# Key norms taken from the diagonal of K K^T on VectorE, one decay product placed behind the v taps, and a later lane load

## The chip, the cores and the metric

The kernel runs on one core of one Trainium2 chip. The metric is the device time of one execution in microseconds. TensorE, VectorE, ScalarE and GpSimd compute; SyncE (SP) issues DMAs, and so does ScalarE's queue. All five run their own instruction streams in order and meet through semaphores.

## The reference

One layer: a gated delta-rule attention block with a residual, and a mixture-of-experts block with a residual. The change touches only the first. What matters of it:

```python
mixed = silu(conv4(concat([q, k, v])))          # causal convolution with 4 taps per channel
q, k = l2norm(q), l2norm(k)                     # x * rsqrt(sum(x * x) + 1e-6), 16 heads of 128
beta, g = sigmoid(b), -exp(A_log) * softplus(a + dt_bias)
def step(state, ts):                            # over 256 positions, 8 sequences, 32 value heads
    state = state * g_t
    delta = b_t * (v_t - k_t @ state)
    state = state + outer(k_t, delta)
    return state, q_t @ state
core = core * rsqrt(mean(core * core) + 1e-6) * (1 + norm_w) * silu(z)
out = core @ W_out.T
```

## The kernel before

The recurrence is computed in chunks of 128 positions. For every key head and sequence the kernel needs products K K^T and Q K^T, multiplied by a decay matrix (`AB`), and the inverse of a unit triangular 128 x 128 matrix made of the same product. The inverse is built from 32 x 32 diagonal blocks, which GpSimd inverts, and from matmuls on TensorE.

The work is a stream of 64 items: `NPASS` = 16 key heads (`n`), each with four groups (`s`) of two sequences. A call of `slot(it)` on each engine works on several items at once: the recurrence of `it` (phases 0 to 7), the end of `before` = `it.at(-1)`, the v projection of `i1`, the K K^T and decay products of `i2`, and the q/k projection of `i3`. The order of the work is the order in which each engine's `slot` lists its calls; nothing else schedules it. On TensorE a slot begins with `phase0(it, 0)`.

The round of an item's diagonal blocks runs over two slots. In the slot in which the item is `i2`:

- TensorE's `step1(i2, bi)` writes K K^T and Q K^T of one sequence (batch `bi`) into banks 2 and 3.
- VectorE's `decayed(i2, bi)` multiplies them by the decays `E` into `AB` (two `tensor_tensor`, L1019) and signals `a_ab`. The decays come from ScalarE's `decays(i2, bi)`: exponentials of the gates (`GB`, `GM`) with the bias `biasJ`, which holds the gate of the position less the logarithm of the sum of squares of k. So the key norm is divided out inside the exponential.
- SP's `blocks_out(i2)` waits for both products (`a_ab`) and stores the 32 x 32 diagonal blocks to `a_blocks` (four DMAs, L348).
- ScalarE's `lanes_in(i2)` waits until they have landed and loads them, spread over the partitions, into `AL` (one DMA of 512 KB, L762).
- GpSimd's `invert(i2)` works on them with 62 small operations (L1225, L1229).

In the next slot, where the item is `i1`, SP's `inverses_in(i1)` stores the inverse to `x_blocks` (L359) and, when it has landed, reloads it into `Y` (four DMAs, L367). On SP this stands behind `blocks_out` of the item that is `i2` in that slot. VectorE's `diagonal_blocks(i1)` waits for `Y` and transposes it into `X` (L1108). The slot after begins on TensorE with `phase0(it, 0)`, which reads `X` (L521).

The norms: ScalarE squares q and k (`square_kq`), TensorE sums the squares over partitions with one-column matmuls against ones (`kq_sums`, L462, at the end of a slot), and ScalarE's `norms(i2)` at the start of the next slot takes the logarithm of both, the norm of k (`nk`) and the inverse norm of q (`rq`). VectorE's `bias_j(i2)` makes `biasJ`.

Other names: `taps_kq(i3, ct)` and `taps_v(i1, vt)` are VectorE's three older taps of the convolution (three chained `scalar_tensor_tensor`, L1024), each behind ScalarE's `tap_kq` (L773) or `tap_v` (L800), which copies the bank with the newest tap. `scaled_v` (L1062) makes `R0`, `take_r1` (L1071) `R1`. `gated` (L1081) multiplies by the gate ahead of TensorE's `project_out` (L614). `add_output` is L1090, `add_squares` L1098.

Of the kernel before, what the change touches and what calls it, by code (L numbers as in the profile page):

```python
# [14 lines left out]
ALU = mybir.AluOpType  # L15
# [3 lines left out]
P = 128  # L19
NB, S, D = 8, 256, 256  # L20
T = NB * S
NT = T // P
# [76 lines left out]
def block_kernel(nc, x, Wkq, Wv, Wz, Wo, cwkq, cwv, Wba, dt_bias, A_log, norm_w, Wg, W1, W3, W2, sw1, sw3, sw2,  # L99
                 out, g_dram, xd_dram, oe_dram, a_dram, x_dram):  # L100
    with ExitStack() as ctx:
        def sb(name, shape, dt=F32):
            return ctx.enter_context(nc.sbuf_tensor(name, shape, dt))
# [51 lines left out]
        rq = sb("rq", [P, NT])  # L155
        biasJ = sb("biasJ", [P, 2, NT])
        ssO = sb("ssO", [P, NT])
# [52 lines left out]
        kq_si = Signal(sem("kq_si"), 2)  # L210
        kq_sq = Signal(sem("kq_sq"), 2)
        kq_ss = Signal(sem("kq_ss"), 1)
# [10 lines left out]
        b_rq = Signal(sem("b_rq"), 1)  # L223
        b_bias = Signal(sem("b_bias"), 1)
        g_mask = Signal(sem("g_mask"), 2)
        e_ex = Signal(sem("e_ex"), 8)
        a_pe = Signal(sem("a_pe"), 2)
        a_ab = Signal(sem("a_ab"), 4)
        l_st = Signal(sem("l_st"), 16 * NQ)
# [52 lines left out]
        with nc.Block() as block:  # L282
# [3 lines left out]
            def _(sp):  # L286
# [51 lines left out]
                def blocks_out(it):  # L338
                    if not it.live:
                        return  # L340
                    r = it.s % 2
                    wait(sp, l_in, it.at(-1), 16)
                    seen()
                    wait(sp, a_ab, it, 4)
# [52 lines left out]
            def _(pe):  # L397
# [105 lines left out]
                def step1(it, bi):  # L503
                    if not it.live:
                        return
                    b = 2 * (it.s % 2) + bi
                    wait(pe, kq_si, it, 2)
                    wait(pe, a_ab, it, 2 * bi)
                    mm(bank[2][:, :], KQ[:, b, 1, 0:P], KQ[:, b, :, :].rearrange("p a t -> p (a t)"),  # L509
                       start=True, stop=True)  # L510
                    mm(bank[3][:, 0:S], KQ[:, b, 1, P:S], KQ[:, b, :, P:S], start=True, stop=True)\  # L511
                        .then_inc(a_pe.sem, 1)

                def phase0(it, bi):
                    if not it.live:
                        return
                    wait(pe, y_dg, it, 3)
                    wait(pe, a_ab, it, 4)
# [144 lines left out]
            def _(act):  # L663
# [53 lines left out]

                def norms(it):
# [3 lines left out]
                    wait(act, b_bias, it.at(-4), 1)  # L722
                    wait(act, kq_ss, it, 1)
                    a(lns[:, :, s4], bank[0][:, 0:8].rearrange("p (a t) -> p a t", a=2), ACT.Ln, bias=epsb[:, 1:2])\
                        .then_inc(b_ln.sem, 1)
                    wait(act, b_ln, it, 1)
                    wait(act, r_1, it.at(-4), 2)
                    a(nk[:, s4], lns[:, 1, s4], ACT.Exp, scale=0.5).then_inc(b_nk.sem, 1)
                    a(rq[:, s4], lns[:, 0, s4], ACT.Exp, scale=-0.5).then_inc(b_rq.sem, 1)

                def decays(it, bi):
                    if not it.live:
                        return
                    wait(act, b_bias, it, 1)
                    wait(act, g_mask, it, 2)
                    wait(act, a_ab, it.at(-1), 2 * bi + 2)
                    t = 4 * it.s + 2 * bi
                    for v in range(2):
                        a(E[:, bi, v, 0:S], GB[:, it.s % 2, 2 * bi + v, :], ACT.Exp, bias=biasJ[:, v, t:t + 1])\
                            .then_inc(e_ex.sem, 1)  # L740
                        a(E[:, bi, v, S:3 * P], GM[:, 2 * bi + v, :], ACT.Exp, bias=biasJ[:, v, t + 1:t + 2])\
                            .then_inc(e_ex.sem, 1)
# [21 lines left out]
                def tap_kq(it, ct):  # L764
                    if not it.live:
                        return
                    if ct == 0:
                        wait(act, t_kq, it.n, 1)
                        wait(act, kq_ss, it, 0)
                    else:  # L770
                        wait(act, kq_si, it, 1)
# [11 lines left out]

                def square_kq(it, ct):
                    if not it.live:
                        return
                    wait(act, kq_si, it, ct + 1)
                    wait(act, kq_ss, it, 0)
                    b = 2 * (it.s % 2)
                    o = junk[:, :].rearrange("p (b t) -> p b t", b=2) if ct == 0 else cbuf[:, 0, :, :]  # L790
                    a(o, KQ[:, b:b + 2, ct, :], ACT.Square).then_inc(kq_sq.sem, 1)

# [138 lines left out]
            def _(dve):  # L931
# [62 lines left out]

                def bias_j(it):
                    if not it.live:
                        return
                    s4 = slice(4 * it.s, 4 * it.s + 4)
                    wait(dve, e_ex, it.at(-4), 8)
                    if isinstance(it.n, int) and (it.n, it.s) == (0, 0):  # L1000
                        dve.wait_ge(s_tg, 1)
                    wait(dve, b_ln, it, 1)
                    tg = TG[:, s4, bass.ds(2 * it.n, 2)].rearrange("p t v -> p v t")
                    v_.tensor_tensor(biasJ[:, :, s4], tg, lns[:, 1, s4].unsqueeze(1).to_broadcast([P, 2, 4]),
                                     ALU.subtract).then_inc(b_bias.sem, 1)

                def decayed(it, bi):
                    if not it.live:
                        return
                    b = batch(it, bi)  # L1010
                    wait(dve, ph7, it.at(-4), 2)
# [98 lines left out]
                def slot(it):  # L1110
                    before, i1, i2, i3 = it.at(-1), it.at(1), it.at(2), it.at(3)
                    bias_j(i2)
                    gated(before, 0)
# [558 lines left out]
```

## Time and the profile before

| | |
|---|---|
| time, median of 3 runs | 2473.86 us (2470.72 to 2474.07) |
| the profiled execution: its time | 2465.47 us |
| its span, first to last instruction | 2463.7 us |
| TensorE busy | 2218.4 us (90%) |
| TensorE weight loads busy | 1703.3 us (69%) |
| VectorE busy | 1407.1 us (57%) |
| ScalarE busy | 1380.8 us (56%) |
| GpSimd busy | 1301.4 us (53%) |
| granted TensorE clock, mean | 0.899 of full |

The shares are of the whole span. The stream of 64 items fills most of it; a prologue stands ahead of it and the expert block behind. In the stretch from 500 to 2000 us every slot repeats the one before, so that the rows of a few neighbouring slots stand for all.

### The profile page before, as it was taken

To read this page: it belongs to the slowest core of one execution; us is meant where nothing else is said; L and a number is where in the kernel's file an instruction comes from. 1 tells how busy PE (TensorE), PEld (TensorE's weight loads), DVE (VectorE), ACT (ScalarE), POOL (GpSimd) and SP (SyncE) were. 2 spreads that over 40 slices of the span, in tenths; PEclk is the share of its full clock that TensorE was granted. 3 is DMA by queue.
4 is the path that set the end of the run, shared out by engine and by line. 5 is a ranking of instruction groups with operands and counts; after the bars stand their busy time and mean duration, and the time that the engine had idled before them with its cause. 6 is when DMAs were issued, how large, how long until landed. Compare 5 with 4: busy or idle time off the path is not lost. (4 is left out here: it accounts for less than half of the span.)

```text
span 2463.7 us, 43348 instructions
## 1 busy us (share of the span) xinstructions
PE 2218.4 (90%) x13764; PEld 1703.3 (69%) x13764; DVE 1407.1 (57%) x2557; ACT 1380.8 (56%) x3307; POOL 1301.4 (53%) x4298
## 2 busy tenths in 40 slices
PE   2579999999999999999999999999999999968863
PEld 1257777777777777777777777777777777755552
DVE  5346666666666666666666666666666666553101
ACT  3446666666666666666666666666666666531110
POOL 1166556666655656566666565666556665602002
PEclk8679999999999999999999999999999999987986
DMA  1222222222222222221222222222222222130123
GB/s 40 86 58 51 54 52 52 55 52 52 55 55 57 56 48 57 56 55 48 56 51 59 52 61 49 52 56 57 54 52 54 52 53 50 35 110 34 39 79 107
DMA packets 267378, 138.86 MB, mean 56 GB/s; under 512 B 214832, under 2 KB 233232, under 8 KB 267024
## 3 DMA queue, kind: packets, MB, share of 16 engines
q1 hardware_dynamic: 239760, 64.79, 11.9%
q10 hardware_dynamic: 25856, 67.11, 9.8%
q0 software_dynamic: 1536, 4.20, 0.5%
q8 instruction: 111, 1.82, 0.3%
q14 instruction: 115, 0.94, 0.1%
HBM read 110.62 MB, written 25.43 MB: 55 GB/s over the span
## 5 line engine op out<-in xcount | busy, mean ns | idle before, releaser
L1225 POOL TENSOR_TENSOR tmpL<-AL,XL 128x60 f32<-128x60 f32 (+24 forms) x1984 | 561.5, 283 | 624.3 <-DMA AL<-a_blocks 473.9
L1229 POOL TENSOR_TENSOR XL<-XL,tmpL 128x60 f32<-128x60 f32 (+24 forms) x1984 | 577.3, 291 | 155.4
L1024 DVE SCALAR_TENSOR_TENSOR cbuf<-bank,ckq,cbuf 128x510 f32<-128x510 f32 (+2 forms) x384 | 286.7, 747 | 98.4 <-ACT cbuf L773 89.0
L1024 DVE SCALAR_TENSOR_TENSOR cbuf<-bank,cv,cbuf 128x510 f32<-128x510 f32 (+2 forms) x384 | 286.3, 745 | 17.0 <-ACT cbuf L800 6.0
L1108 DVE STREAM_TRANSPOSE X<-Y 32x256 f32<-32x256 f32 x192 | 83.3, 434 | 314.8 <-DMA Y<-x_blocks 310.8
L614 PE MATMUL bank<-wo,zs 128*128 128x256 f32 x1024 | 245.7, 383 | 1.1 <-DVE zs L1081 0.9
L1019 DVE TENSOR_TENSOR AB<-E,bank 128x1024 f32<-128x1024 f32 (+1 forms) x256 | 231.8, 947 | 6.0 <-PE bank L511 3.7
L773 ACT ACTIVATE cbuf<-bank,ckq 128x512 f32<-128x512 f32 x128 | 87.9, 687 | 258.0 <-PE bank L415 246.0
L521 PE MATMUL bank<-X,AB 128*128 128x64 f32 x1024 | 163.9, 313 | 59.5 <-DVE X L1108 58.8
L415 PE MATMUL bank<-xnT,wkq 128*128 128x512 f16 x768 | 191.9, 387 | 15.7 <-DVE cbuf L1024 13.7
L614 PEld LDWEIGHTS bank<-wo,zs 128*128 128x128 f32 x1024 | 184.8, 190 | 21.3 <-issue 1.4
L415 PE MATMUL bank<-xnT,wz 128*128 128x512 f16 (+1 forms) x816 | 197.2, 379 | 1.7 <-issue 1.7
L521 PEld LDWEIGHTS bank<-X,AB 128*128 128x128 f32 x1024 | 151.7, 227 | 62.5 <-DVE X L1108 61.6
L415 PE MATMUL bank<-xnT,wv 128*128 128x512 f16 x768 | 187.9, 381 | 0.0
L509 PE MATMUL bank<-KV 128*128 128x512 f32 x256 | 176.5, 780 | 0.7 <-DVE AB L1019 0.7
L800 ACT ACTIVATE cbuf<-bank,cv 128x512 f32<-128x512 f32 x128 | 87.7, 685 | 143.7 <-PE bank L415 143.6
L1081 DVE TENSOR_TENSOR zs<-bank,zs 128x512 f32<-128x512 f32 x128 | 88.0, 687 | 134.9 <-PE bank L602 134.9
L817 ACT ACTIVATE zs<-bank 128x512 f32<-128x512 f32 x128 | 76.4, 597 | 154.2 <-PE bank L415 154.2
L530 PEld LDWEIGHTS bank<-U32b,Y 128*128 128x128 f32 x1024 | 135.5, 199 | 6.2 <-ACT U32b L827 0.3
L415 PEld LDWEIGHTS bank<-xnT,wkq 128*128 128x128 f16 x768 | 76.2, 100 | 91.0 <-DVE cbuf L1024 15.5
L415 PEld LDWEIGHTS bank<-xnT,wz 128*128 128x128 f16 (+1 forms) x816 | 79.6, 98 | 77.7 <-issue 1.9
L530 PE MATMUL bank<-U32b,Y 128*128 128x64 f32 x1024 | 132.6, 274 | 0.1
(183 smaller groups left out, 4449.3 us busy)
## 6 DMA issues: line engine op xcount, KB each, us to landing
GB<-g_rows ACTq DMA_DIRECT2D x64, 512.0 KB, 4.8
AL<-a_blocks ACTq DMA_DIRECT2D x64, 512.0 KB
a_blocks<-AB SPq DMA_DIRECT2D x256, 32.0 KB, 1.7
x_blocks<-XL SPq DMA_DIRECT2D x64, 128.0 KB, 4.3
Y<-x_blocks SPq DMA_DIRECT2D x256, 32.0 KB, 2.3
AB<-in_W SPq DMA_DIRECT2D x12, 352.0 KB, 3.9
wst<-in_Wkq SPq DMA_DIRECT2D x16, 256.0 KB, 3.6
wst<-in_Wv SPq DMA_DIRECT2D x16, 256.0 KB, 2.5
```

The costliest lines, as they stand in the source:

```text
L415: ins = mm(out_, w[:, wh, kc, cols], xnT[:, xh, kc, blk * 512:(blk + 1) * 512], start=(i == 0), stop=(i == len(steps) - 1))
L509: mm(bank[2][:, :], KQ[:, b, 1, 0:P], KQ[:, b, :, :].rearrange("p a t -> p (a t)"), start=True, stop=True)
L521: ins = mm(bank[5][:, m * 64:m * 64 + 64], a_units(it)[:, 4 * bi + m, :], even_blocks(units(X, it, bi)[:, m, :]), start=True, stop=True)
L530: ins = mm(bank[5][:, m * 64:m * 64 + 64], units(Y, it, bi)[:, m, :], U32b[:, m, :], start=True, stop=True)
L614: ins = mm(bank[4][:, c * D:(c + 1) * D], zs[:, v, b * S + c * P:b * S + (c + 1) * P], wo[:, v, :], start=(v == 0), stop=(v == 1))
L773: a(cbuf[:, 0, :, :].rearrange("p b t -> p (b t)"), bank[0][:, :], ACT.Copy, scale=ckq[:, 1 - ct, 3:4]).then_inc(kq_w3.sem, 1)
L800: a(cbuf[:, 1, :, :].rearrange("p b t -> p (b t)"), bank[1][:, :], ACT.Copy, scale=cv[:, vt, 3:4]).then_inc(v_w3.sem, 1)
L1019: v_.tensor_tensor(o, e, kk, ALU.mult).then_inc(a_ab.sem, 1)
L1024: ins = v_.scalar_tensor_tensor(out=c, in0=ps[:, :, 0:S - d], scalar=taps[:, 3 - d:4 - d], in1=c, op0=ALU.mult, op1=ALU.add)
L1081: v_.tensor_tensor(zs[:, :, b * S:(b + 1) * S], bank[4][:, :].rearrange("p (v t) -> p v t", v=2), zs[:, :, b * S:(b + 1) * S], ALU.mult).t ...
L1225: g_.tensor_tensor(t, a_blk[:, j, j + 1:BLK].unsqueeze(1).to_broadcast([P, k, m]), XL[:, r, 0:k, j].unsqueeze(2).to_broadcast([P, k, m]), ...
L1229: ins = g_.tensor_tensor(o, o, t, ALU.subtract)
```

## The change

Four things change together.

1. The sum of squares of k is no longer made by a square and matmuls. It is the diagonal of K K^T, which `step1` has put in PSUM: the new `k_squares(it, bi)` on VectorE multiplies each 128 x 128 diagonal block, plus epsilon, by the identity and sums each row (`scalar_tensor_tensor` with an accumulator output), and takes the reciprocal (`kin`). It is called first in `decayed(it, bi)`.
2. The decays no longer hold the key norm. Their bias is the gate `TG` itself, `biasJ` and `bias_j` are gone, and `decayed` multiplies by `kin` as well: four `scalar_tensor_tensor`, one for each value head and half, in place of two `tensor_tensor`. `a_ab` counts batches now.
3. `square_kq` becomes `square_q`, `kq_sums` sums q alone, `norms(i2)` becomes `q_norms(i2)` and `k_norms(i1)`; the norm of k is taken one slot later, from `ssk`.
4. Two calls move: on VectorE `decayed(i2, 1)` stands behind `taps_v(i1, 0)`, and on ScalarE `lanes_in(i2)` stands behind `tap_v(i1, 1)`.

```diff
                 def kq_sums(it, z_before):
...
-                    wait(pe, kq_sq, it, 2)
+                    wait(pe, kq_cv, it, 2)
+                    wait(pe, kq_sq, it, 1)
                     if z_before.live:
                         wait(pe, z_ev, z_before, 1)
-                    for ct, sq in ((0, junk[:, :]), (1, cbuf[:, 0, :, :].rearrange("p b t -> p (b t)"))):
-                        for i in range(4):
-                            ins = mm(bank[0][:, 4 * ct + i:4 * ct + i + 1], sq[:, i * P:(i + 1) * P], onesc[:, :],
-                                     start=True, stop=True)
+                    for i in range(4):
+                        ins = mm(bank[0][:, i:i + 1], junk[:, i * P:(i + 1) * P], onesc[:, :], start=True, stop=True)
                     ins.then_inc(kq_ss.sem, 1)
...
+                def k_norms(it):
+                    if not it.live:
+                        return
+                    s4 = slice(4 * it.s, 4 * it.s + 4)
+                    wait(act, b_nk, it.at(-4), 1)
+                    wait(act, k_dg, it, 4)
+                    a(lns[:, 1, s4], ssk[:, s4], ACT.Ln).then_inc(b_lk.sem, 1)
+                    wait(act, b_lk, it, 1)
                     wait(act, r_1, it.at(-4), 2)
                     a(nk[:, s4], lns[:, 1, s4], ACT.Exp, scale=0.5).then_inc(b_nk.sem, 1)
...
-                        a(E[:, bi, v, 0:S], GB[:, it.s % 2, 2 * bi + v, :], ACT.Exp, bias=biasJ[:, v, t:t + 1])\
+                        h = 2 * it.n + v
+                        a(E[:, bi, v, 0:S], GB[:, it.s % 2, 2 * bi + v, :], ACT.Exp, bias=TG[:, t, h:h + 1])\
                             .then_inc(e_ex.sem, 1)
...
-                    norms(i2)
+                    q_norms(i2)
+                    k_norms(i1)
...
-                    square_kq(i3, 0)
-                    lanes_in(i2)
+                    square_q(i3)
 
                     take_d0(it, 0)
                     take_u32(it, 1)
                     square_core(before, 1)
                     silu_v(i1, 0)
                     tap_v(i1, 1)
+                    lanes_in(i2)
 
                     silu_kq(i3, 1)
-                    square_kq(i3, 1)
...
+                def k_squares(it, bi):
+                    if not it.live:
+                        return
+                    t = 2 * batch(it, bi)
+                    wait(dve, b_nk, it.at(-4), 1)
+                    wait(dve, k_inv, it, bi)
+                    wait(dve, a_pe, it, bi + 1)
+                    for c, kk in ((0, bank[2][:, S:S + P]), (1, bank[3][:, P:2 * P])):
+                        v_.scalar_tensor_tensor(out=dgj[:, c, :], in0=kk, scalar=EPS, in1=ident[:, :], op0=ALU.add,
+                                                op1=ALU.mult, accum_out=ssk[:, t + c:t + c + 1]).then_inc(k_dg.sem, 1)
+                    wait(dve, k_dg, it, 2 * bi + 2)
+                    v_.reciprocal(kin[:, t:t + 2], ssk[:, t:t + 2]).then_inc(k_inv.sem, 1)
...
-                    wait(dve, a_pe, it, bi + 1)
-                    for lo, w, ps in ((0, S, bank[2][:, :]), (S, P, bank[3][:, 0:S])):
-                        e = E[:, bi, :, lo:lo + w].unsqueeze(2).to_broadcast([P, 2, 2, w])
-                        kk = ps.rearrange("p (a i) -> p a i", a=2).unsqueeze(1).to_broadcast([P, 2, 2, w])
-                        o = AB[:, 2 * b:2 * b + 2, 2 * lo:2 * lo + 2 * w].rearrange("p v (a i) -> p v a i", a=2)
-                        v_.tensor_tensor(o, e, kk, ALU.mult).then_inc(a_ab.sem, 1)
+                    wait(dve, k_inv, it, bi + 1)
+                    for c, lo, w, ps in ((0, 0, S, bank[2][:, :]), (1, S, P, bank[3][:, 0:S])):
+                        for v in range(2):
+                            e = E[:, bi, v, lo:lo + w].unsqueeze(1).to_broadcast([P, 2, w])
+                            o = AB[:, 2 * b + v, 2 * lo:2 * lo + 2 * w].rearrange("p (a i) -> p a i", a=2)
+                            ins = v_.scalar_tensor_tensor(out=o, in0=ps.rearrange("p (a i) -> p a i", a=2),
+                                                          scalar=kin[:, 2 * b + c:2 * b + c + 1], in1=e,
+                                                          op0=ALU.mult, op1=ALU.mult)
+                    ins.then_inc(a_ab.sem, 1)
...
                     scaled_v(it, 0)
-                    decayed(i2, 1)
                     if it.s == 0:
                         weights_z(it.n)
 
                     taps_v(i1, 0)
+                    decayed(i2, 1)
```

What stands on VectorE in the middle of a slot, from `add_output(before, 0)` to the first k tap, before the change (`AB<-E,bank` is the decay product, `cbuf<-bank,ckq` and `cbuf<-bank,cv` are taps):

```order
L1090 TENSOR_TENSOR xacc<-xacc,bank 128x512
L1024 SCALAR_TENSOR_TENSOR cbuf<-bank,ckq,cbuf 128x2x255
L1024 SCALAR_TENSOR_TENSOR cbuf<-bank,ckq,cbuf 128x2x254
L1024 SCALAR_TENSOR_TENSOR cbuf<-bank,ckq,cbuf 128x2x253
L1062 TENSOR_SCALAR R<-KV,nk 128x256
L1019 TENSOR_TENSOR AB<-E,bank 128x2x512
L1019 TENSOR_TENSOR AB<-E,bank 128x2x256
L1024 SCALAR_TENSOR_TENSOR cbuf<-bank,cv,cbuf 128x2x255
L1024 SCALAR_TENSOR_TENSOR cbuf<-bank,cv,cbuf 128x2x254
L1024 SCALAR_TENSOR_TENSOR cbuf<-bank,cv,cbuf 128x2x253
L1024 SCALAR_TENSOR_TENSOR cbuf<-bank,ckq,cbuf 128x2x255
```

The same place after the change, from `scaled_v` on (`dgj,ssk<-bank,ident` and `kin<-ssk` are `k_squares`):

```order
L1080 TENSOR_SCALAR R<-KV,nk 128x256
L1042 SCALAR_TENSOR_TENSOR cbuf<-bank,cv,cbuf 128x2x255
L1042 SCALAR_TENSOR_TENSOR cbuf<-bank,cv,cbuf 128x2x254
L1042 SCALAR_TENSOR_TENSOR cbuf<-bank,cv,cbuf 128x2x253
L1016 SCALAR_TENSOR_TENSOR dgj,ssk<-bank,ident 128x128 x2
L1019 RECIPROCAL kin<-ssk 128x2
L1034 SCALAR_TENSOR_TENSOR AB<-bank,kin,E 128x512 x2
L1034 SCALAR_TENSOR_TENSOR AB<-bank,kin,E 128x256 x2
L1042 SCALAR_TENSOR_TENSOR cbuf<-bank,ckq,cbuf 128x2x255
```

The second decay product has changed places with the three v taps, and has three operations ahead of it and two more of its own.

ScalarE's order around the lane load, before the change (`junk<-KV` is the first square, `cbuf<-KV` the second, `cbuf<-bank,cv` is `tap_v(i1, 1)`):

```order
L791 ACTIVATE junk<-KV 128x512
L762 DMA AL<-a_blocks 128x1x1024
L849 ACTIVATE D<-bank 128x256
L827 ACTIVATE U32b<-bank 32x4x32 x2
L876 ACTIVATE junkO,ssO<-core 128x256 x2
L809 ACTIVATE KV<-bank 128x4x128
L800 ACTIVATE cbuf<-bank,cv 128x512
L782 ACTIVATE KV<-cbuf 128x2x256
L791 ACTIVATE cbuf<-KV 128x512
```

And after it:

```order
L803 ACTIVATE junk<-KV 128x512
L862 ACTIVATE D<-bank 128x256
L840 ACTIVATE U32b<-bank 32x4x32 x2
L889 ACTIVATE junkO,ssO<-core 128x256 x2
L822 ACTIVATE KV<-bank 128x4x128
L813 ACTIVATE cbuf<-bank,cv 128x512
L775 DMA AL<-a_blocks 128x1x1024
L795 ACTIVATE KV<-cbuf 128x2x256
```

The lane load has moved past five groups of activations, and the second square is gone.

## Rows read from the trace of the kernel before

**Rows 1.** Waits from 500 to 2000 us: us in total, times, longest.
```profile
DVE X L1108 <- DMA Y<-x_blocks: 217.0, 46, 7.1
...
PE bank L521 <- DVE X L1108: 34.7, 23, 2.7
```

**Rows 2.** One line of the source, 500 to 2000 us: GpSimd's copy, once a slot.
```profile
L1216 POOL COPY XL<-XI x46: 397/398/401, 518.7 to 1970.0; 128x256 f32<-128x256 f32 x46
```

**Rows 3.** Timeline of TensorE, 885 to 955 us: start, us, what [idle before <-releaser].
```profile
888.91 1.97 PE L521 MATMUL bank<-X,AB 128*128 128x64 f32 x8 [2.21 <-DVE X L1108]
...
910.81 1.95 PE L614 MATMUL bank<-wo,zs 128*128 128x256 f32 x8
...
919.78 1.03 PE L462 MATMUL bank<-onesc,cbuf 128*128 128x1 f32 x8
920.67 1.57 PE L521 MATMUL bank<-X,AB 128*128 128x64 f32 x8
...
953.37 1.97 PE L521 MATMUL bank<-X,AB 128*128 128x64 f32 x8 [1.52 <-DVE X L1108]
```

**Rows 4.** Timeline of VectorE, 886 to 956 us.
```profile
889.92 0.15 DVE L1098 TENSOR_TENSOR ssA<-ssA,ssO 128x4 f32<-128x4 f32 x1
...
896.87 1.81 DVE L1019 TENSOR_TENSOR AB<-E,bank 128x1024 f32<-128x1024 f32 x2
898.60 0.68 DVE L1090 TENSOR_TENSOR xacc<-xacc,bank 128x512 f32<-128x512 f32 x1
899.79 2.31 DVE L1024 SCALAR_TENSOR_TENSOR cbuf<-bank,ckq,cbuf 128x510 f32<-128x510 f32 x3 [0.51 <-ACT cbuf L773]
...
902.28 1.81 DVE L1019 TENSOR_TENSOR AB<-E,bank 128x1024 f32<-128x1024 f32 x2
...
907.15 2.31 DVE L1024 SCALAR_TENSOR_TENSOR cbuf<-bank,ckq,cbuf 128x510 f32<-128x510 f32 x3 [0.83 <-ACT cbuf L773]
909.37 0.68 DVE L1081 TENSOR_TENSOR zs<-bank,zs 128x512 f32<-128x512 f32 x1
...
918.51 1.36 DVE L1108 STREAM_TRANSPOSE X<-Y 32x256 f32<-32x256 f32 x3 [3.58 <-DMA Y<-x_blocks]
...
951.95 1.36 DVE L1108 STREAM_TRANSPOSE X<-Y 32x256 f32<-32x256 f32 x3 [5.99 <-DMA Y<-x_blocks]
```

**Rows 5.** Timeline of SP's DMA issues, 868 to 956 us.
```profile
904.20 1.93 SPq L348 DMA_DIRECT2D a_blocks<-AB  x4
906.45 0.38 SPq L359 DMA_DIRECT2D x_blocks<-XL  x1
908.69 1.79 SPq L367 DMA_DIRECT2D Y<-x_blocks  x4
...
940.62 0.38 SPq L359 DMA_DIRECT2D x_blocks<-XL  x1
948.50 1.78 SPq L367 DMA_DIRECT2D Y<-x_blocks  x4
```

**Rows 6.** Timeline of ScalarE, 886 to 945 us.
```profile
902.91 0.69 ACT L800 ACTIVATE cbuf<-bank,cv 128x512 f32<-128x512 f32 x1 [2.23 <-PE bank L415]
...
907.44 0.53 ACTq L762 DMA_DIRECT2D AL<-a_blocks  x1
...
910.50 0.68 ACT L800 ACTIVATE cbuf<-bank,cv 128x512 f32<-128x512 f32 x1
...
938.48 0.53 ACTq L762 DMA_DIRECT2D AL<-a_blocks  x1
```

**Rows 7.** Timeline of GpSimd at the start of an inversion.
```profile
917.83 0.24 POOL L1225 TENSOR_TENSOR tmpL<-AL,XL 128x31 f32<-128x31 f32 x1 [8.89 <-DMA AL<-a_blocks]
```

**Rows 8.** Groups by form, 500 to 2000 us: busy us, mean ns | idle before.
```profile
L1024 DVE SCALAR_TENSOR_TENSOR cbuf<-bank,ckq,cbuf 128x510 f32<-128x510 f32 x94 | 70.4, 749 | 55.0 <-ACT cbuf L773 54.6
...
L1071 DVE SCALAR_TENSOR_TENSOR R<-KV,nk,bank 128x256 f32<-128x256 f32 x93 | 44.7, 481 | 10.4 <-PE bank L568 8.9
L876 ACT ACTIVATION_READ_ACCUMULATOR junkO<-core 128x1 f32 x184 | 35.2, 191 | 0.0
```

More of the change, by code:

```diff
@@ L155, in block_kernel @@
         rq = sb("rq", [P, NT])
-        biasJ = sb("biasJ", [P, 2, NT])
+        ssk = sb("ssk", [P, NT])
+        kin = sb("kin", [P, NT])
+        dgj = sb("dgj", [P, 2, P])
         ssO = sb("ssO", [P, NT])
@@ L210, in block_kernel @@
         kq_si = Signal(sem("kq_si"), 2)
-        kq_sq = Signal(sem("kq_sq"), 2)
+        kq_sq = Signal(sem("kq_sq"), 1)
         kq_ss = Signal(sem("kq_ss"), 1)
@@ L223, in block_kernel @@
         b_rq = Signal(sem("b_rq"), 1)
-        b_bias = Signal(sem("b_bias"), 1)
+        b_lk = Signal(sem("b_lk"), 1)
+        k_dg = Signal(sem("k_dg"), 4)
+        k_inv = Signal(sem("k_inv"), 2)
         g_mask = Signal(sem("g_mask"), 2)
@@ L227, in block_kernel @@
         a_pe = Signal(sem("a_pe"), 2)
-        a_ab = Signal(sem("a_ab"), 4)
+        a_ab = Signal(sem("a_ab"), 2)
         l_st = Signal(sem("l_st"), 16 * NQ)
@@ L343, in blocks_out @@
                     seen()
-                    wait(sp, a_ab, it, 4)
+                    wait(sp, a_ab, it, 2)
                     seen()
@@ L507, in step1 @@
                     wait(pe, kq_si, it, 2)
-                    wait(pe, a_ab, it, 2 * bi)
+                    wait(pe, a_ab, it, bi)
                     mm(bank[2][:, :], KQ[:, b, 1, 0:P], KQ[:, b, :, :].rearrange("p a t -> p (a t)"),
@@ L517, in phase0 @@
                     wait(pe, y_dg, it, 3)
-                    wait(pe, a_ab, it, 4)
+                    wait(pe, a_ab, it, 2)
                     wait(pe, y_3, it, bi)
@@ L721, in norms @@
                     s4 = slice(4 * it.s, 4 * it.s + 4)
-                    wait(act, b_bias, it.at(-4), 1)
+                    wait(act, c_ev, it.at(-4), 4)
                     wait(act, kq_ss, it, 1)
-                    a(lns[:, :, s4], bank[0][:, 0:8].rearrange("p (a t) -> p a t", a=2), ACT.Ln, bias=epsb[:, 1:2])\
-                        .then_inc(b_ln.sem, 1)
+                    a(lns[:, 0, s4], bank[0][:, 0:4], ACT.Ln, bias=epsb[:, 1:2]).then_inc(b_ln.sem, 1)
                     wait(act, b_ln, it, 1)
+                    a(rq[:, s4], lns[:, 0, s4], ACT.Exp, scale=-0.5).then_inc(b_rq.sem, 1)
+                def k_norms(it):
[6 more added lines that the diff above has]
+                    wait(act, b_lk, it, 1)
                     wait(act, r_1, it.at(-4), 2)
                     a(nk[:, s4], lns[:, 1, s4], ACT.Exp, scale=0.5).then_inc(b_nk.sem, 1)
-                    a(rq[:, s4], lns[:, 0, s4], ACT.Exp, scale=-0.5).then_inc(b_rq.sem, 1)
                 def decays(it, bi):
@@ L733, in decays @@
                         return
-                    wait(act, b_bias, it, 1)
+                    if (it.n, it.s) == (0, 0):
+                        act.wait_ge(s_tg, 1)
                     wait(act, g_mask, it, 2)
-                    wait(act, a_ab, it.at(-1), 2 * bi + 2)
+                    wait(act, a_ab, it.at(-1), bi + 1)
                     t = 4 * it.s + 2 * bi
                     for v in range(2):
-                        a(E[:, bi, v, 0:S], GB[:, it.s % 2, 2 * bi + v, :], ACT.Exp, bias=biasJ[:, v, t:t + 1])\
+                        h = 2 * it.n + v
+                        a(E[:, bi, v, 0:S], GB[:, it.s % 2, 2 * bi + v, :], ACT.Exp, bias=TG[:, t, h:h + 1])\
                             .then_inc(e_ex.sem, 1)
-                        a(E[:, bi, v, S:3 * P], GM[:, 2 * bi + v, :], ACT.Exp, bias=biasJ[:, v, t + 1:t + 2])\
+                        a(E[:, bi, v, S:3 * P], GM[:, 2 * bi + v, :], ACT.Exp, bias=TG[:, t + 1, h:h + 1])\
                             .then_inc(e_ex.sem, 1)
@@ L768, in tap_kq @@
                         wait(act, t_kq, it.n, 1)
-                        wait(act, kq_ss, it, 0)
+                        wait(act, kq_si, it.at(-1), 2)
                     else:
@@ L782, in silu_kq, with square_q @@
                     a(KQ[:, b:b + 2, ct, :], cbuf[:, 0, :, :], ACT.Silu).then_inc(kq_si.sem, 1)
-                def square_kq(it, ct):
+                def square_q(it):
                     if not it.live:
                         return
-                    wait(act, kq_si, it, ct + 1)
+                    wait(act, kq_si, it, 1)
                     wait(act, kq_ss, it, 0)
                     b = 2 * (it.s % 2)
-                    o = junk[:, :].rearrange("p (b t) -> p b t", b=2) if ct == 0 else cbuf[:, 0, :, :]
-                    a(o, KQ[:, b:b + 2, ct, :], ACT.Square).then_inc(kq_sq.sem, 1)
+                    a(junk[:, :].rearrange("p (b t) -> p b t", b=2), KQ[:, b:b + 2, 0, :], ACT.Square)\
+                        .then_inc(kq_sq.sem, 1)
                 def tap_v(it, vt):
@@ L993, in weights_o @@
                                          ALU.mult).then_inc(wo_sc.sem, 1)
-                def bias_j(it):
+                def k_squares(it, bi):
                     if not it.live:
                         return
[L998 to L1005, printed above, removed]
+                    t = 2 * batch(it, bi)
[7 more added lines that the diff above has]
+                    v_.reciprocal(kin[:, t:t + 2], ssk[:, t:t + 2]).then_inc(k_inv.sem, 1)
                 def decayed(it, bi):
@@ L1010, in decayed @@
                     b = batch(it, bi)
+                    k_squares(it, bi)
                     wait(dve, ph7, it.at(-4), 2)
@@ L1111, in slot @@
                     before, i1, i2, i3 = it.at(-1), it.at(1), it.at(2), it.at(3)
-                    bias_j(i2)
                     gated(before, 0)
```

2 lines of the change are left out of this document (1 added, 1 removed).

## The prediction, made before the changed kernel was run

> **What bounds the kernel now.** I read four things in turn: the waits of the steady part, the mean slot, the timelines of three neighbouring slots, and the mean durations by form. The waits [rows 1] show VectorE's diagonal transposes (L1108) waiting 217.0 us in 46 slots for the `Y` reload, and TensorE waiting behind them before `phase0` in 23 slots. A slot lasts (1970.0 - 518.7) / 45 = 32.25 us [rows 2]. The three slots that I work with start (`phase0`) at 888.91, 920.67 and 953.37 [rows 3]; TensorE waited 2.21, 0 and 1.52 us ahead of them. So it is full in one slot of two, and something over two slots sets the pace.
>
> That something is the round of one item's diagonal blocks. In the slot that starts at 888.91 the second decay product ends at 902.28 + 1.81 = 904.09 [rows 4] and SP issues `a_blocks` at 904.20 [rows 5], 15.3 us into the slot. ScalarE issues the lane load at 907.44 [rows 6], once the blocks have landed; GpSimd starts on it at 917.83 [rows 7]; the inverse leaves at 940.62, `Y` is asked for at 948.50 [rows 5], the transposes run 951.95 to 953.31 [rows 4], and `phase0` starts at 953.37. From `a_blocks` to `phase0` that is 49.2 us, and 15.3 + 49.2 = 64.5 us are the two slots.
>
> The transfers of neighbouring items also meet. The inverse of the item ahead leaves at 906.45, right behind the four block stores, and is reloaded from 908.69, but the transposes start only at 918.51, 0.7 us after the lane load of 907.44 is in. Alone, the same reload takes 951.95 - 948.50 = 3.45 us. The other way round, the inverse issued at 940.62, 2.1 us behind the lane load of 938.48, needs until 948.50. Whichever short-row transfer overlaps the lane load ends about with it.
>
> **The change, part by part.** TensorE loses four of eight one-column matmul groups in `kq_sums`: eight instructions of 1.03 us [rows 3], -1.0 us a slot, at the slot's end, where TensorE waits for the transposes in half the slots: it shortens only full slots. ScalarE loses one `Square` and gains one small activation; VectorE loses `biasJ`. Both lie where the engines wait, so I cost them at nothing; were TensorE's work alone the bound, the -1.0 us would be all of the gain.
>
> `k_squares` comes in front of each decay product. The forms of `scalar_tensor_tensor` from PSUM take 749 ns at 510 columns and 481 at 256 [rows 8], 1.055 ns a column, so about 0.35 us for 128. An operation starts some 0.08 us before its neighbour ends (L1090 at 898.60, the product ahead of it until 896.87 + 1.81 = 898.68 [rows 4]). Two of the short ones so come to 0.62 us; the two sums must be read out, at ScalarE's price of 191 ns each less the overlap [rows 8], 0.10 each; the reciprocal, which waits for the sums, is of the size of L1098, 0.15 us [rows 4]. With 0.08 for the two waits inside that is 1.05 us a batch. From below: nothing for the read-outs or waits, 0.8; from above: 0.19 for each and 0.3 for the reciprocal, 1.4.
>
> One rule of the Trainium skill bears on this: "VectorE: DVE Perf Modes", section "Two Vector instructions with no wait between them", says that an operation with an accumulator output is two instructions. The rows show this only on ScalarE; by that rule of the Trainium skill the read-outs are there and the price is 1.05 us; without them it would be 0.85.
>
> The product itself becomes four operations: 2 x 0.75 + 2 x 0.48 - 3 x 0.08 = 2.22 us against 1.81 [rows 4], +0.41. So each batch costs VectorE +1.45 us (1.2 to 1.8).
>
> Now the place. In the slot of 888.91 the first batch ends 1.45 later; the q taps waited 0.51 us there for ScalarE, so they start 0.9 late, at 900.7, and VectorE is through with them and the `R` copy at 903.15 (902.28 - 899.79 = 2.49 later, as now). The v taps come next and need ScalarE's copy, 902.91 + 0.69 = 903.60 [rows 6]; they start at 903.64 and give way 2.31 - 0.08 later, at 905.87. The second product starts there instead of at 902.28 (+3.6) and takes 1.45 more: **`a_blocks` leaves 5.05 us later**, at 20.3 us into the slot. A full TensorE can't hide that, since what follows is the round above.
>
> Who is behind: on SP the store of the inverse of the item ahead stands behind `a_blocks` in one queue, so it cannot leave before 20.3 + 2.25. On VectorE the k taps start at 909.1 instead of 907.15, `gated` follows to 912.0, and TensorE's output projection, at 910.81, waits 1.2 us. TensorE's own work in such a slot ends at 920.67 + 1.2 - 1.0, 31.9 us after the start. The lane load moves to behind the v copy that ends at 910.50 + 0.68 [rows 6]; the blocks land 3.2 us after 20.3, at 23.5, and ScalarE gets there at 22.3, so the load still leaves as soon as it may, 3.2 us behind `a_blocks`; the move costs nothing and frees ScalarE for 1.2 us. At its old place, at 907.44, ScalarE would stand until 909.25 + 3.24 = 912.5.
>
> So the middle slot's pattern becomes that of every slot: blocks at 20.3; inverse of the item ahead right behind them, as at 904.20 and 906.45; its reload a microsecond behind the lane load; transposes done 919.87 - 904.20 = 15.7 us after the blocks. A slot is then 20.3 + 15.7 + 0.05 = **36.05 us**, where TensorE would be done in 31.9. It is consistent: GpSimd starts 13.6 us after the blocks and needs until 36.4 (917.83, 940.62), which is 20.6 us into the next slot, before the inverse may leave at 22.5. The two-slot round alone would ask for (20.3 + 49.2) / 2 = 34.75, less. 36.05 - 32.25 = 3.8 us on 62 slots is +236 us; filling and emptying the pipeline +4. The tail, the expert part, is untouched. Profiled execution: 2465.5 + 240 = 2705 us; the runs shown have their median 8.4 us above the profiled one, and I forecast a little up that way, **2708 us**.
>
> **The rivals.**
> - *The reload slips between the lane load's rows.* For it: the two are on different queues, and at 906.45 the store of the inverse landed in 2.2 us. Against it: the reload of 908.69, 1.25 us behind the lane load, needed 9.8. If it slips through, the two-slot round sets 34.75: +2.5 x 62 = +155, 2625 us. The Trainium skill's page "DMA: Bandwidth & Descriptors", section "Queues, rings and completion order", has each DMA engine take packets in turn from the queues; by that rule the short reload need not wait for the end of the load, and the time would be this rival's. The rows above speak against it as far as they go.
> - *Faster: the lane load gets out of the way.* Were it to reach the DMA engines only after the reload of the item ahead, each item would have 3.24 + 10.4 (907.44 to 917.83) + 22.8 + 2.24 + 3.45 + 1.4 = 43.5 us from blocks to `phase0`, a slot would be (20.3 + 43.5) / 2 = 31.9 us, TensorE would need about as long, and the 62 slots would save 22 us: 2445. It decides when ScalarE comes to the load after 20.3 + 4.5 + 3.45 = 28.2 us; I find it there at 22.3.
> - *The summing costs more.* At 1.8 us a batch `a_blocks` is 5.7 late, the slot's first work slows further behind the longer wait (the same eight matmuls took 1.97 us at 888.91, after a wait, and 1.57 at 920.67, without one [rows 3]), and a slot is 37 us or more: 2765 to 2800.
> - *No change*: the late blocks would have to be absorbed by GpSimd's wait for the lane load (8.89 us at 917.83 [rows 7]). They aren't, since that wait is for these very blocks.
>
> **How the numbers follow.** Forecast 0.72 (its own range 2645 to 2765, from 1.2 to 1.8 us a batch, which is +-0.6 us a slot or 37 us, and transposes that end 15.2 to 16.2 us after the blocks, another 31), first rival 0.13, dearer summing 0.06, faster 0.06, no change 0.03. The range from 2620 to 2770 leaves out the faster case, no change and part of the dearest. 0.2% is 5 us, about what a measurement here can tell. Faster 0.06, same 0.03, slower 0.91.
>
> **What would show it.** `a_blocks` issued 20 us behind `phase0` instead of 15.3; the diagonal transposes waiting for `Y` in every slot and TensorE some 4 us behind them, in every slot; the store of the inverse always 2 us behind `a_blocks`; `scalar_tensor_tensor` on the diagonal at about 0.35 us. I am wrong if the reload lands well before GpSimd starts, or if the blocks leave within 18 us.

## The result, and the profile after

The changed kernel takes 2688.85 us (median of 4 runs, 2679.89 to 2690.03), the kernel before 2473.97 (4 runs, 2470.72 to 2476.11): ratio 1.0862, 95% interval 1.0835 to 1.0888, or +214.9 us. Forecast were 2708 and +234. The profiled execution took 2679.89 us.

The page of the changed kernel, busy time by engine:

```profile
span 2678.1 us, 43225 instructions
PE 2202.4 (82%) x13252; PEld 1680.6 (63%) x13252; DVE 1516.9 (57%) x3389; ACT 1355.6 (51%) x3310; POOL 1296.2 (48%) x4298
```

No engine is near full: work was taken from TensorE, and the kernel became longer. The waits of the steady part, 500 to 2200 us (us in total, times, longest):

```profile
POOL tmpL L1242 <- DMA AL<-a_blocks: 511.1, 47, 12.9
DVE X L1126 <- DMA Y<-x_blocks: 329.1, 47, 7.8
...
PE bank L524 <- DVE X L1126: 163.9, 47, 4.3
```

TensorE waited for the transposes in 23 of 46 slots before [rows 1], 34.7 us in all. Now it does in 47 of 47, 3.5 us each time. GpSimd's copy, once a slot, gives the mean slot:

```profile
L1233 POOL COPY XL<-XI x48: 396/396/398, 515.0 to 2192.4; 128x256 f32<-128x256 f32 x48
```

(2192.4 - 515.0) / 47 = 35.69 us, against 32.25 [rows 2]; 3.44 us on 62 slots are 213 us. One slot from beginning to end, on TensorE (start, us, what, [idle before, releaser]), answering to [rows 3]:

```profile
958.18 1.97 PE L524 MATMUL bank<-X,AB 128*128 128x64 f32 x8 [3.26 <-DVE X L1126]
...
982.18 1.96 PE L617 MATMUL bank<-wo,zs 128*128 128x256 f32 x8 [0.89 <-DVE zs L1099]
...
995.26 1.97 PE L524 MATMUL bank<-X,AB 128*128 128x64 f32 x8 [3.95 <-DVE X L1126]
```

VectorE in the same slot, answering to [rows 4]:

```profile
967.10 0.28 DVE L1016 SCALAR_TENSOR_TENSOR dgj<-bank,ident 128x128 f32<-128x128 f32 x1
967.31 0.08 DVE L1016 DVE_READ_ACCUMULATOR dgj<-bank,ident 128x1 f32 x1
967.31 0.29 DVE L1016 SCALAR_TENSOR_TENSOR dgj<-bank,ident 128x128 f32<-128x128 f32 x1
967.52 0.09 DVE L1016 DVE_READ_ACCUMULATOR dgj<-bank,ident 128x1 f32 x1
967.64 0.17 DVE L1019 RECIPROCAL kin<-ssk 128x2 f32<-128x2 f32 x1
967.95 2.19 DVE L1034 SCALAR_TENSOR_TENSOR AB<-bank,kin,E 128x512 f32<-128x512 f32 x4
970.06 0.68 DVE L1108 TENSOR_TENSOR xacc<-xacc,bank 128x512 f32<-128x512 f32 x1
...
973.95 2.31 DVE L1042 SCALAR_TENSOR_TENSOR cbuf<-bank,cv,cbuf 128x510 f32<-128x510 f32 x3 [0.73 <-ACT cbuf L813]
...
977.02 2.19 DVE L1034 SCALAR_TENSOR_TENSOR AB<-bank,kin,E 128x512 f32<-128x512 f32 x4
...
993.84 1.36 DVE L1126 STREAM_TRANSPOSE X<-Y 32x256 f32<-32x256 f32 x3 [7.47 <-DMA Y<-x_blocks]
```

SP's DMA issues of two slots, answering to [rows 5], and under them the lane load on ScalarE and the start of GpSimd's inversion:

```profile
942.92 1.79 SPq L352 DMA_DIRECT2D a_blocks<-AB  x4
...
979.32 1.93 SPq L352 DMA_DIRECT2D a_blocks<-AB  x4
981.43 0.38 SPq L363 DMA_DIRECT2D x_blocks<-XL  x1
983.67 1.78 SPq L371 DMA_DIRECT2D Y<-x_blocks  x4
```

```profile
982.96 0.53 ACTq L775 DMA_DIRECT2D AL<-a_blocks  x1
```

```profile
993.36 0.24 POOL L1242 TENSOR_TENSOR tmpL<-AL,XL 128x31 f32<-128x31 f32 x1 [12.15 <-DMA AL<-a_blocks]
```

Read together: the second product ends at 979.21 and the blocks leave at 979.32, 21.1 us into the slot instead of 15.3. Behind them, 2.1 us later, goes the inverse of the item ahead. Its reload is asked for at 983.67, 0.7 us behind the lane load of 982.96; it comes in only when that load does: GpSimd starts at 993.36, the transposes at 993.84. They end at 995.20, 15.9 us after the blocks, and TensorE starts 0.06 us later. Over the slots from 500 to 2000 us the blocks leave 20.2 us into the slot in the mean, and the transposes end 15.5 us behind them; that is the whole slot. In the slot shown TensorE's work ended 3.95 us earlier.

### The profile page after: what moved, and what is told of

Same layout as the page of the kernel before. It is cut to its first block and busy times, and to the rows that moved or that the text cites. A ratio compares the mean times of both kernels' runs of the same rounds, so it can differ in the third digit from the quotient of the medians.

```text
span 2678.1 us, 43225 instructions
## 1 busy us (share of the span) xinstructions
PE 2202.4 (82%) x13252; PEld 1680.6 (63%) x13252; DVE 1516.9 (57%) x3389; ACT 1355.6 (51%) x3310; POOL 1296.2 (48%) x4298
## 5 line engine op out<-in xcount | busy, mean ns | idle before, releaser
L1242 POOL TENSOR_TENSOR tmpL<-AL,XL 128x60 f32<-128x60 f32 (+24 forms) x1984 | 552.0, 278 | 845.4 <-DMA AL<-a_blocks 694.9
L524 PE MATMUL bank<-X,AB 128*128 128x64 f32 x1024 | 178.6, 333 | 234.9 <-DVE X L1126 234.9
L524 PEld LDWEIGHTS bank<-X,AB 128*128 128x128 f32 x1024 | 164.8, 244 | 240.4 <-DVE X L1126 240.4
L1034 DVE SCALAR_TENSOR_TENSOR AB<-bank,kin,E 128x512 f32<-128x512 f32 (+1 forms) x512 | 280.7, 611 | 18.9 <-DVE kin L1019 0.9
L840 ACT ACTIVATE U32b<-bank 32x128 f32<-32x128 f32 x256 | 68.7, 268 | 197.1 <-PE bank L524 192.3
L795 ACT ACTIVATE KV<-cbuf 128x512 f32<-128x512 f32 x128 | 80.8, 631 | 144.8 <-DMA a_blocks<-AB 131.0
```

Of the source, the lines that this page charges most:

```text
L1034: ins = v_.scalar_tensor_tensor(out=o, in0=ps.rearrange("p (a i) -> p a i", a=2), scalar=kin[:, 2 * b + c:2 * b + c + 1], in1=e, op0=ALU.m ...
L1242: g_.tensor_tensor(t, a_blk[:, j, j + 1:BLK].unsqueeze(1).to_broadcast([P, k, m]), XL[:, r, 0:k, j].unsqueeze(2).to_broadcast([P, k, m]), ...
```

## The experiments

Each stands against the kernel before, run on the same chip; times compare best by the ratio, since the kernel before had its median at 2465.96, 2476.24 and 2466.10 us in the three groups of runs. Slots are read from the same line of GpSimd as above. "After" is the changed kernel.

| kernel | us | ratio (95%) | slot, us |
|---|---|---|---|
| changed kernel | 2688.85 | 1.0862 (1.0835 to 1.0888) | 35.69 |
| a_dec_early: after, second product early again | 2579.25 | 1.0445 (1.0388 to 1.0503) | 34.16 |
| b_dec_late: before, product late | 2602.37 | 1.0559 (1.0502 to 1.0615) | 34.22 |
| a_lanes_back: after, lane load back | 2649.89 | 1.0745 (1.0686 to 1.0805) | 35.18 |
| b_lanes_late: before, lane load late | 2566.78 | 1.0388 (1.0322 to 1.0454) | 33.98 |
| a_split: after, lane load in four | 2315.18 | 0.9362 (0.9332 to 0.9392) | 29.98 |
| b_split: before, lane load in four | 2371.67 | 0.9590 (0.9559 to 0.9620) | 30.93 |
| a_split_early: a_split, product early | 2290.06 | 0.9250 (0.9220 to 0.9279) | 29.46 |
| a_split_early_sum8: and eight sum groups | 2370.58 | 0.9617 (0.9583 to 0.9652) | 30.81 |
| a_pairs: after, lane load in two | 2988.29 | one run | 40.66 |

### The place of the second product

a_dec_early undoes it in the changed kernel, b_dec_late does it alone in the kernel before:

```diff
+                    decayed(i2, 1)
                     if it.s == 0:
                         weights_z(it.n)

                     taps_v(i1, 0)
-                    decayed(i2, 1)
```

> The changed kernel with the second decay product back ahead of the v taps; summing, four products and the late lane load stay. Theory (the time at which the blocks leave sets the slot): blocks leave about 3.1 us earlier, 17.1 to 18 us into the slot, ScalarE comes to the lane load some 1.5 us after they have landed, and the reload of the item ahead is then asked for just ahead of the lane load. If it gets through, TensorE's own 31.9 us bound the slot and the time is 2450 to 2500 us; if it is caught in part, up to 2560. Rival (what costs is VectorE's added work, wherever it stands): within 60 us of the changed kernel, 2630 us or more.

> The kernel before with one edit: the second decay product behind the v taps; no summing of k, no four products. Theory: blocks leave 3.6 us later, at about 18.9 us; every slot shows the pattern in which the reload of the item ahead ends with the lane load, a slot of 18.9 + 15.4 = 34.3 us, +2.05 us on 62 slots, about 2600 us (2580 to 2640). Rival (VectorE's added work is what costs): no work is added, so within 15 us of 2474.

b_dec_late met its expectation in time: without one added operation, the place costs 5.6%, some 138 us. It did not get there by the expected path. The blocks leave 17.5 us into the slot in the mean (14.9 before), not 18.9, and TensorE seldom waits for the transposes. It waits in the middle of every slot (500 to 2000 us):

```profile
PE bank L568 <- ACT D L849: 104.5, 44, 3.1
...
PE bank L521 <- DVE X L1108: 8.0, 12, 2.1
```

That is 2.4 us a slot, for a slot 2.0 us longer. ScalarE comes to the lane load, here at its old place, and stands there until the later blocks have landed; its copy `D`, which TensorE needs next, stands behind the load. That the time came out as expected is in part luck.

a_dec_early met neither: it gave back about half of the loss, less than the main theory asked and more than its rival allowed. Its SP issues and lane load:

```profile
979.18 1.81 SPq L352 DMA_DIRECT2D a_blocks<-AB  x4
...
984.92 1.87 SPq L371 DMA_DIRECT2D Y<-x_blocks  x4
```

```profile
984.14 0.53 ACTq L775 DMA_DIRECT2D AL<-a_blocks  x1
```

```profile
994.44 1.36 DVE L1126 STREAM_TRANSPOSE X<-Y 32x256 f32<-32x256 f32 x3 [5.26 <-DMA Y<-x_blocks]
```

The blocks left early, but now the lane load left 4.96 us behind them, since ScalarE came to its new place late. The reload of 984.92 again met it, and the transposes started 15.3 us behind the blocks. The later lane load, which cost 29 us while the blocks were late (next section), costs more once they are early: that is read from these rows and from b_lanes_late, since the changed kernel with both calls moved back was not run.

### The place of the lane load

a_lanes_back undoes it in the changed kernel, b_lanes_late does it alone in the kernel before:

```diff
                     square_q(i3, 1)
+                    lanes_in(i2)
...
                     tap_v(i1, 1)
-                    lanes_in(i2)
```

> The changed kernel with the lane load back behind the square of q in ScalarE's queue. Theory: the load can't leave earlier, since it waits for the blocks; ScalarE stands there for about 5 us, the copies behind it (D, U32b) come late, and TensorE waits some 4 us more in the middle of the slot, which uses up its 4 us of waiting at the slot's end: 2690 to 2780 us. Rival (the late load was part of the loss): faster than the changed kernel, below 2680.

> The kernel before with one edit: the lane load behind the second v copy on ScalarE. Theory: the load leaves 3.7 us later and the inversion with it; the blocks' round grows by that and the inverse and its reload still meet the next lane load: a slot of about 34 us, 2585 us (2540 to 2620). Rival (a later load gets out of the reload's way and frees ScalarE): 2474 or less.

b_lanes_late came out inside its expectation: 3.9% slower by the move alone. SP's and ScalarE's rows show a lane load 5.57 us behind the blocks instead of 3.24 [rows 5, 6], 2.3 us later where 3.7 were expected:

```profile
934.40 2.00 SPq L348 DMA_DIRECT2D a_blocks<-AB  x4
```

```profile
939.97 0.53 ACTq L762 DMA_DIRECT2D AL<-a_blocks  x1
```

a_lanes_back went against my expectation and with its rival: it is faster than the changed kernel, by 0.0117 in the ratio, 29 us. ScalarE stands as foreseen at the old place, waiting for the blocks to land:

```profile
970.81 0.53 ACTq L775 DMA_DIRECT2D AL<-a_blocks  x1
971.44 0.38 ACT L862 ACTIVATE D<-bank 128x256 f32<-128x256 f32 x1 [5.28 <-DMA a_blocks<-AB]
```

and TensorE stands 3.65 us behind it. But this is in the middle of the slot, and the slot's start has no wait:

```profile
949.43 1.08 PE L524 MATMUL bank<-X,AB 128*128 128x64 f32 x8
...
971.88 0.79 PE L571 MATMUL bank<-D,AB 128*128 128x128 f32 x4 [3.65 <-ACT D L862]
974.23 3.73 PE L617 MATMUL bank<-wo,zs 128*128 128x256 f32 x8
```

The eight matmuls ahead of the decay products take 1.08 us instead of 1.97, and the blocks leave 967.54 - 949.43 = 18.1 us into the slot. The slow stretch falls on the output projection (3.73 us instead of 1.96), for which no block waits. The next slot starts at 985.66, 3.0 us after its transposes are done (981.27 + 1.37, on VectorE): what sets the slot here is TensorE's own work with the 3.65 us in it, 36.2 us this time and 35.18 in the mean. In the changed kernel the same slow stretch stands at the start of the slot (windows: us, busy us and instructions by engine, granted clock, DMA share, GB/s):

```profile
958.00:965.00 7.00, 6.82 (x24) 5.61 (x25) 1.84 (x5) 3.67 (x11) 5.59 (x19) 0.51 0.21 62
965.00:990.00 25.00, 24.11 (x164) 18.04 (x164) 19.08 (x42) 12.27 (x27) 12.61 (x42) 1.00 0.21 43
```

After 3.26 us of waiting TensorE was granted 0.51 for the next 7 us, its 1.2 GHz level, and 2.4 GHz after that. The Trainium skill, "TensorE: Matmul & The Clock Gate", describes such a drop after idling. The trace agrees. These two kernels differ in where in the slot the drop falls.

The two moves and the rest add up along one chain of kernels, in ratios: place of the product 1.0559, with all else that the change adds and drops but the lane load's place 1.0745 (a_lanes_back), with the lane load later 1.0862: about +138, +46 and +29 us. But the shares hang on the order. The other chain begins with the lane load later, 1.0388 (b_lanes_late), goes on to 1.0445 (a_dec_early) and then to 1.0862: +96, +14 (not clear of the noise) and +103 us. In both, the two moves cost far more than the work that was added.

### The lane load itself

If the round from blocks to transposes sets the pace, a shorter lane load must give back more than anything else. The load copies `a_blocks` to four groups of 32 partitions by a broadcast of 4 in one DMA. The split asks for the same bytes in four DMAs (the waits on `l_in` count 64 instead of 16):

```diff
-src = a_dram[r].rearrange("q u j i -> (q u) (j i)").unsqueeze(0)
-act.dma_start(AL[:, r, :], src.to_broadcast([4, NQ * IU, BLK * BLK])).then_inc(l_in.sem, 16)
+src = a_dram[r].rearrange("q u j i -> (q u) (j i)")
+for c in range(4):
+    act.dma_start(AL[c * NQ * IU:(c + 1) * NQ * IU, r, :], src).then_inc(l_in.sem, 16)
```

> The changed kernel with the lane load as four DMAs of 32 partitions each in place of one with a broadcast over four. Theory (the 10 us of the lane load are what the reload ends with, and they are a matter of how the one DMA is spread over the DMA engines): the load lands in 4 to 5 us, the reload of the item ahead soon after, the blocks' round shrinks to some 57 us for two slots, and TensorE's own work bounds the slot at about 31 us: 2380 to 2440 us. Rival (the load takes 10 us however it is cut, 512 KB against short rows): no change from 2689.

> The kernel before with the same split lane load. Theory: the two-slot round falls below TensorE's own work, every slot is as the full ones of before, 31.2 us or somewhat less for want of slow starts: -1.05 us on 62 slots, 2390 to 2415 us. Rival: no change from 2474.

a_split, the lane load on ScalarE, the start of the inversion on GpSimd, SP's reload and VectorE's transposes:

```profile
904.66 1.73 ACTq L776 DMA_DIRECT2D AL<-a_blocks  x4
```

```profile
909.04 0.24 POOL L1243 TENSOR_TENSOR tmpL<-AL,XL 128x31 f32<-128x31 f32 x1 [4.41 <-DMA AL<-a_blocks]
```

```profile
905.79 1.79 SPq L371 DMA_DIRECT2D Y<-x_blocks  x4
```

```profile
909.75 1.37 DVE L1127 STREAM_TRANSPOSE X<-Y 32x256 f32<-32x256 f32 x3 [1.12 <-DMA Y<-x_blocks]
```

The load is in after 4.4 us, against 10.4 in one DMA, and the reload issued in its midst needs 4.0 instead of 10.2 (983.67 to 993.84). TensorE no longer waits for the transposes ahead of `phase0`. Both kernels were faster than the ranges that I expected, the changed one by more, and their order turned round: ratio 0.9362 against 0.9590.

> The changed kernel with the split lane load and the second decay product back ahead of the v taps. Theory: with the round out of the way the place of the product matters only through the order on VectorE: within 30 us of the same kernel with the product behind the taps, and TensorE's lost 1.0 us of sums shows: 2380 to 2440 us. Rival (the place of the product costs as it did with the slow load): 100 us apart.

a_split_early puts the second product back to its early place as well. It is the best version, 186 us faster than the kernel before. Its time is far below the expected range; the step to a_split, 25 us, is within the 30 us expected: the place cost 138 us in the kernel before and costs 25 now.

> The changed kernel with the lane load as two DMAs of 64 partitions, each a broadcast over two, in place of one with a broadcast over four. Theory (a DMA is spread over as many DMA engines as its outermost dimension, here the broadcast, allows): each of the two is served by half as many engines, and the load takes longer than the 10 us of one DMA, 15 us or more, and the kernel 2800 us or more. Rival (two DMAs at once are simply two streams, as four are): the load lands in 6 to 8 us, between the four and the one, and the kernel takes 2320 to 2550 us.

a_pairs is the split in two, each a broadcast of 2 to 64 partitions:

```profile
1221.32 1.03 ACTq L776 DMA_DIRECT2D AL<-a_blocks  x2
```

```profile
1236.12 0.24 POOL L1244 TENSOR_TENSOR tmpL<-AL,XL 128x31 f32<-128x31 f32 x1 [15.54 <-DMA AL<-a_blocks]
```

14.8 us for the same 512 KB, and some 300 us more than the changed kernel, in its one run. So it is not the number of DMAs that helps, and the order 4.4, 10.4, 14.8 us follows the outermost count of the source as each DMA carries it: 32, 4, 2. The Trainium skill, "DMA: Bandwidth & Descriptors", section "Why a DMA increments its semaphore by 16 and not by 1", has a DMA spread over the largest number of engines, up to 16, that divides the slowest dimension of both its sides; by that rule 32 rows go to 16 engines, a broadcast of 4 to four, one of 2 to two. The traces agree. This is what each DMA queue moved in a stretch within the load (packets, MB, share of 16 engines; q10 holds the lane load and the other loads of ScalarE, q1 those of SP), first the changed kernel from 989 to 991 us, then a_pairs from 1231 to 1234 us, then a_split from 906 to 907 us:

```profile
q10 hardware_dynamic: 32, 0.13, 24.6%
q1 hardware_dynamic: 35, 0.00, 2.0%
```

```profile
q10 hardware_dynamic: 37, 0.15, 12.3%
```

```profile
q10 hardware_dynamic: 101, 0.28, 96.3%
```

The one DMA keeps a quarter of the engines busy, four of 16; the two of a_pairs together an eighth, so that they share the same two; the four of a_split nearly all.

The first pair of rows also shows how the short reload is held. Its packets and those of the lane load come about one for one, 35 and 32, but a lane packet has 4 KB and a short one 128 bytes. In that stretch the two queues together take 26.6% of the engines' time, so little else is busy than the lane load's four engines: what is left of the reload stands on these four and goes at the pace of the large packets. This is worked out from the counts; a reload kept off the four engines was not run.

### Where the gain of the changed kernel comes from

a_split_early_sum8 repeats the four groups of one-column sums of q in a_split_early (nothing reads the second half):

```diff
-for i in range(4):
-    mm(bank[0][:, i:i+1], junk[:, i*P:(i+1)*P], onesc[:, :], ...)
+for i in range(8):
+    mm(bank[0][:, i:i+1], junk[:, (i % 4)*P:(i % 4 + 1)*P], onesc[:, :], ...)
```

> The kernel with the split lane load and the early second product, with its four groups of one-column sums of q done twice (the second four go to columns that nothing reads), so that TensorE does as many as before the change. Theory (with the blocks' round out of the way TensorE's work bounds the slot, and the four groups less are most of what the change gains over the kernel before): +0.9 us on 62 slots, 56 us over 2290, 2335 to 2365 us. Rival (the slot is bound by GpSimd or VectorE): less than 15 us.

It costs 0.0367 in the ratio, 91 us (80 by the medians, of two groups of runs; 84 by the slots), more than 62 slots x 0.9 us = 56 and than the 2335 to 2365 us expected. It lands near b_split (ratios 0.9617 and 0.9590, with intervals that overlap): with a short lane load, and the late product left out, the four sum groups are about all that the change gains. What lies above 56 shows in the clock. A slot of a_split_early, and one of a_split_early_sum8:

```profile
903.42 1.05 PE L466 MATMUL bank<-onesc,junk 128*128 128x1 f32 x8
904.33 1.08 PE L524 MATMUL bank<-X,AB 128*128 128x64 f32 x8
905.25 0.66 PE L562 MATMUL bank<-R,Y 128*128 128x128 f32 x4
```

```profile
903.59 1.95 PE L466 MATMUL bank<-onesc,junk 128*128 128x1 f32 x16
905.40 1.69 PE L525 MATMUL bank<-X,AB 128*128 128x64 f32 x8
906.88 1.17 PE L563 MATMUL bank<-R,Y 128*128 128x128 f32 x4
...
936.91 1.08 PE L525 MATMUL bank<-X,AB 128*128 128x64 f32 x8
```

With sixteen one-column matmuls in a row the work behind them ran at the lower clock in one of these two slots, with no wait ahead of it: 1.69 and 1.17 us instead of 1.08 and 0.66. From 500 to 2000 us the slot's first eight matmuls take more than 1.2 us, with no wait ahead of them, in 16 of 48 slots; in b_split, which has as many sums, in 13 of 48; in a_split and a_split_early, with half the sums, in none. Over 500 to 1800 us the granted clock of a_split_early and of a_split_early_sum8 is

```profile
500.00:1800.00 1300.00, 1282.04 (x8637) 965.85 (x8636) 973.24 (x2172) 893.55 (x2213) 865.51 (x2915) 1.00 0.27 59
```

```profile
500.00:1800.00 1300.00, 1285.04 (x8621) 993.45 (x8620) 927.85 (x2076) 855.98 (x2124) 828.11 (x2790) 0.98 0.24 57
```

TensorE is busy 1282 and 1285 of 1300 us (98.6 and 98.8%): in these two kernels it is the bound.

## Why the prediction was right, and where it was not

- **The bound** (the round of the diagonal blocks, and not TensorE's work): right for the changed kernel. With 1 us less of TensorE's work in a slot the kernel got longer, and a lane load 6 us shorter took some 370 us off it (0.15 in the ratio).
- **The blocks leave 5.05 us later, at 20.3**: right in the mean. The slots read are at 21.1 and, in the next one, 1014.94 - 995.26 = 19.7. That the mean came out is in part luck, for terms were off against each other. The first batch's work on VectorE starts 967.10 - 958.18 = 8.9 us into the slot, against 896.87 - 888.91 = 8.0 before [rows 3, 4], which the prediction did not foresee, and the added work is smaller than it said. The summing was put at 1.05 us a batch and takes 967.95 - 967.10 = 0.85: the read-outs are there, 83 ns each, but the second operation starts with the first read-out, so they cost nothing, and the operation of 128 columns takes 284 ns and not 350. The four-part product costs 970.06 - 967.95 = 2.11 us against 1.73 (896.87 to 898.60 [rows 4]), +0.38 for a forecast +0.41. That is 1.23 a batch for 1.45. Of the two prices named in the prediction, the one without the read-outs (0.85) was met, though the read-outs are in the trace, as the Trainium skill, "VectorE: DVE Perf Modes", section "Two Vector instructions with no wait between them", says of an operation with an accumulator output.
- **The inverse stands behind the blocks, its reload ends with the lane load, the transposes 15.7 us after the blocks**: right; 2.1 us, and 15.2 and 15.9 (958.12 - 942.92, 995.20 - 979.32). Every slot has the pattern, so the slot came out at 35.69 for 36.05; 0.36 x 62 = 22 us is about what the forecast was too high by.
- **The place of the second product against its added work**: 3.6 and 1.45 of the 5.05 us in the forecast, 71% the place. Measured, the place costs 138 of 215 us (64%) in the kernel before (b_dec_late), by another path, and 103 (48%) as the last of the edits (a_dec_early to the changed kernel). The 3.6 us themselves were 2.6 in b_dec_late.
- **What waits**: TensorE ahead of `phase0` in every slot, 3.5 us for "some 4"; the output projection 0.89 us for 1.2.
- **"The move costs nothing"** (the lane load's new place): this step failed. The load does leave when it may (3.64 us behind the blocks), as forecast, and ScalarE at the old place would have stood as forecast, 5 us. But the old place is 29 us faster: there the wait falls in mid-slot, the slot's first matmuls run at full clock, and the blocks leave 2 to 3 us earlier; what then sets the slot is TensorE's own work with a wait in it. How much of the 29 us is the clock and how much the order of the waits, no run separates. I had priced a wait by its length alone and not by what runs behind it. In the kernel before the same move costs 96 us.
- **The rival that the reload slips between the lane load's rows**: out; in the slots of the changed kernel GpSimd starts on the lane load 0.4 to 0.8 us ahead of the transposes (993.36 and 993.84 in the rows above), so the two transfers end together. The packets of the two queues do come in turns (35 and 32 in 2 us), as the rival had it, but that does not let the reload through, since a turn of the lane load is a large packet. **Dearer summing**: out, at 0.85. **Faster**, the lane load out of the way: not what this change does. That the reload is fast once the load is out of its way is true: a_split shows it, by a shorter load instead of a later one.

Open is how much a reload kept off the lane load's engines would give. Open too is what the four DMA issues cost on ScalarE (in a_split it stands up to 4.0 us ahead of `KV`); another engine's queue was not tried.

## What to carry to other kernels

Where no engine is full, follow one item round its whole loop, over slots and queues, and price each edit by how much later it lets that loop go on: this change took 1 us a slot from the busiest engine and cost 215 us, and with a shorter loop the same change gained 56 (b_split to a_split), 82 with its product left early. Before moving work about a slow transfer, look at its shape, and at the share of the DMA engines that it keeps busy: the same bytes took 14.8, 10.4 or 4.4 us. When an edit lands on the forecast time, look whether the wait is where it was forecast: in b_dec_late it was not. And a wait may be worth more than its length: ask which work will run at the lower clock behind it.

## What the runs showed of the hardware that I had not expected

- A load of 512 KB took 4.4, 10.4 and 14.8 us as four, one and two DMAs, whose sources had outermost counts 32, 4 and 2; its queue filled 96, 25 and 12% of the 16 DMA engines. A short transfer that overlaps it on another queue was held until it ended (10.2 us in the midst of the long load, 3.45 alone, 4.0 beside the fast one).
- An accumulating VectorE operation is followed by a read-out of 83 ns that overlaps the next operation: the two sums start 0.21 us apart, at 284 ns each.
- Sixteen one-column fp32 matmuls in a row (1.95 us, TensorE busy all the while) were followed by slow first matmuls in 16 of 48 slots, eight (1.05 us) in none: 0.98 against 1.00 granted over 1300 us, and 91 us by the ratio where 56 were due.
